# Experts' second layer with the slots stationary, in three float32r passes

### What does this kernel compute?

```python
C = int(1.25 * T / E)                 # 2048 tokens, 16 experts: 160 slots each
probs = softmax(tokens @ gate_w.T);  expert_idx = argmax(probs)
mask = one_hot(expert_idx, E); locations = cumsum(mask, 0) - 1; mask = mask * (locations < C)
sec_mask = mask[:, :, None] * one_hot(locations, C)
dispatch = einsum('tec,td->ecd', sec_mask, tokens)      # 16 x 160 x 256
h = relu(einsum('ecd,edh->ech', dispatch, w1))          # w1: 16 x 256 x 1024
expert_out = einsum('ech,ehd->ecd', h, w2)              # w2: 16 x 1024 x 256
ans = einsum('tec,ecd->td', probs[:, :, None] * sec_mask, expert_out)
```

### Which lines change?

It does five things. `outward` makes the slots' h stationary and streams w2, 256 columns, each operand split into a high and a low float32r part, in three products (high x high, low x high, high x low); the output comes out with slots on partitions, so `back` and its copies go. Of the 160 slots 128 go this way; the last 32 of four experts share one tile of rows for loading, normalising, transposing, the second layer (`outward_rest`, plain float32, 32-column stationaries side by side) and the scatter. ACT makes the high parts, DVE the low ones, of w2 and of h. Slots have ten buffers in place of three, w2 eight in place of four, and weights of experts 1 and 2 are loaded during attention. Dummy products before the first expert are 130 + 8 + 8 + 8 in place of 120. To make room, tiles of the attention stage and of the experts share memory in another way (left out below).

```diff
-WR = 4
+WR, W2R = 4, 8
+GE = 4
+REST = CAP - P
+NX = 10
...
+        w2_late = tuple(cut([FT, D]) for _ in range(4))
...
+        xd = cut([NX, REC])
+        xd_rest = cut([E // GE, REC])
...
+        w2_parts = tuple(sb(f"w2_{part}", [P, 2, FT, D], F32R) for part in ("high", "low"))
+        cut, again = carver("region_m", 2 * (KD * F + FT * D))
+        w_slot1 = (cut([KD, F]), cut([FT, D]))
+        w_slot2 = (cut([KD, F]), cut([FT, D]))
+        w1_s, w2_s = zip(w_slot0, w_slot1, w_slot2, w_slot3)
+        w2_s = w2_s + w2_late
...
-            def load_w(e):
-                s = e % WR
-                if e == 1:
+            def load_w1(e):
+                if e == 3:
                     sp.wait_ge(pv_pe, NU * B)
-                elif e in (2, 3):
-                    sp.wait_ge(st_pe, 3 * NU * B)
                 elif e >= WR:
                     sp.wait_ge(h_pe, 3 * (e - WR + 1))
-                sp.dma_start(w1_s[s], w1[e].rearrange("(k p) f -> p k f", p=P)).then_inc(w1_in[s], 16)
-                if e >= WR:
-                    sp.wait_ge(y_pe, e - WR + 1)
-                sp.dma_start(w2_s[s], w2[e].rearrange("(j p) d -> p j d", p=P)).then_inc(w2_in[s], 16)
+                for k in range(KD):
+                    sp.dma_start(w1_s[e % WR][:, k], w1[e, k * P:(k + 1) * P, :]).then_inc(w1_in[e % WR], 16)
+
+            def load_w2(e, halves=(0, 1)):
+                if 4 <= e < W2R:
+                    sp.wait_ge(st_pe, 3 * NU * B)
+                elif e >= W2R:
+                    sp.wait_ge(y_rest_pe, e // GE - 1)
+                for i in halves:
+                    j = i * FT // 2
+                    sp.dma_start(w2_s[e % W2R][:, j:j + FT // 2], w2[e, j * P:(j + FT // 2) * P, :].rearrange(
+                        "(j p) d -> p j d", p=P)).then_inc(w2_in[e % W2R], 16)
+
+            def load_ahead(i):
+
+                e, i = 1 + i // 4, i % 4
+                if e == 1 and i == 0:
+                    sp.wait_ge(stack_in[PAIRS - 1], STACKED)
+                    sp.wait_ge(pj_pe, 10 * PAIRS)
+                    sp.wait_ge(pj_act, 8 * PAIRS)
+                    sp.wait_ge(split_ok, 2 * G * PAIRS)
+                if i < 2:
+                    sp.dma_start(w1_s[e][:, i], w1[e, i * P:(i + 1) * P, :]).then_inc(w1_in[e], 16)
+                else:
+                    load_w2(e, (i - 2,))
...
-            load_w(0)
+            load_w1(0)
+            load_w2(0)
...
+                if T - AHEAD_AT in range(8):
+                    load_ahead(T - AHEAD_AT)
+            load_w1(3)
+            for e in (3, 4):
+                load_w2(e)
...
             def load_x(e):
-                if e >= 3:
-                    sp.wait_ge(final_out[(e - 3) % 2], 32 * ((e - 3) // 2 + 1))
-                sp.dma_start(xd[:, e % 3], slots[e * CAP:(e + 1) * CAP, :].rearrange("(j p) r -> p j r", p=HALF)
-                             ).then_inc(xd_in[e % 3], 16)
-            for e in range(3):
+                if e >= NX:
+                    sp.wait_ge(final_out[e % 2], 16 * ((e - NX) // 2 + 1))
+                sp.dma_start(xd[:, e % NX], slots[e * CAP:e * CAP + P, :]).then_inc(xd_in[e % NX], 16)
+
+            def load_rest(g):
+                src = slots.rearrange("(e c) r -> e c r", c=CAP)[GE * g:GE * (g + 1), P:CAP, :]
+                sp.dma_start(xd_rest[:, g], src).then_inc(xd_rest_in[g], 16)
+            load_x(0)
+            load_rest(0)
+            load_x(1)
+            load_w2(5)
+            load_x(2)
+            load_x(3)
+            load_rest(1)
+            load_w2(6)
+            for e in range(4, NX):
                 load_x(e)
-            load_w(2)
-            load_w(3)
+            load_w2(7)
+            load_rest(2)
+            load_rest(3)
             for e in range(E):
                 if e + WR < E:
-                    load_w(e + WR)
-                if e + 3 < E:
-                    load_x(e + 3)
+                    load_w1(e + WR)
+                if e % GE == GE - 1 and e + GE < E - GE:
+                    for i in range(GE):
+                        load_w2(e + GE + 1 + i)
+                if e + NX < E:
+                    load_x(e + NX)
...
                 pool.wait_ge(yo_ok, e + 1)
-                for j in range(2):
+                pool.indirect_dma_start(
+                    out=out_rows, out_offset=bass.IndirectOffsetOnAxis(
+                        ap=xd[:, e % NX, D + 3:REC].bitcast(U32), axis=0),
+                    in_=yo[:, e % 2, :], in_offset=None, bounds_check=TOK - 1, oob_is_err=False
+                ).then_inc(final_out[e % 2], 16)
+                if e % GE == GE - 1:
+                    g = e // GE
+                    pool.wait_ge(yo_rest_ok, g + 1)
                     pool.indirect_dma_start(
                         out=out_rows, out_offset=bass.IndirectOffsetOnAxis(
-                            ap=xd[:, e % 3, j, D + 3:REC].bitcast(U32), axis=0),
-                        in_=yo[:, e % 2, j, :], in_offset=None, bounds_check=TOK - 1, oob_is_err=False
-                    ).then_inc(final_out[e % 2], 16)
-            pool.wait_ge(final_out[0], 32 * (E // 2))
-            pool.wait_ge(final_out[1], 32 * (E // 2))
+                            ap=xd_rest[:, g, D + 3:REC].bitcast(U32), axis=0),
+                        in_=yo_rest, in_offset=None, bounds_check=TOK - 1, oob_is_err=False
+                    ).then_inc(final_rest_out, 16)
...
             def turned(e):
                 act.wait_ge(xdT_pe, e + 1)
-                copy(xdT.rearrange("p k c -> p (k c)"), bank[0][:, 0:KD * CAP]).then_inc(xdT_ok, 1)
-
+                copy(xdT[:, (e // GE) % 2, :, e % GE, 0:P],
+                     bank[0][:, 0:KD * P].rearrange("p (k c) -> p k c", k=KD)).then_inc(xdT_ok, 1)
+
+            def turned_rest(g):
+                act.wait_ge(xdT_rest_pe, g + 1)
+                for k in range(KD):
+                    last = copy(xdT[:, g % 2, k, :, P:CAP],
+                                bank[7][:, k * P:(k + 1) * P].rearrange("p (j c) -> p j c", j=GE))
+                last.then_inc(xdT_rest_ok, 1)
+
+            def w2_high(e, i):
+                if i == 0:
+                    act.wait_ge(w2_in[e % W2R], 32 * (e // W2R + 1))
+                    if e >= 2:
+                        act.wait_ge(y_pe, e - 1)
+                j = i * FT // 2
+                copy(w2_parts[0][:, e % 2, j:j + FT // 2, :], w2_s[e % W2R][:, j:j + FT // 2, :]).then_inc(w2_high_ok, 1)
+
+            act.wait_ge(st_pe, 3 * NU * B)
+            for i in range(2):
+                w2_high(0, i)
             turned(0)
+            turned_rest(0)
             for e in range(E):
-                for i in (0, 2):
+                if e + 1 < E:
+                    w2_high(e + 1, 0)
+                for i in range(3):
+                    n = min(3, FT - 3 * i)
                     act.wait_ge(h_pe, 3 * e + i + 1)
-                    n = 3 if i == 0 else 2
-                    act.activation(hT[:, 3 * i:3 * i + n, :].rearrange("p f c -> p (f c)"),
-                                   bank[1 + i][:, 0:n * CAP], ACT.Relu).then_inc(h_act, 1)
+                    if i == 0 and e >= 1:
+                        act.wait_ge(y_pe, e)
+                    if i == 0 and e % GE == 0 and e >= GE:
+                        act.wait_ge(y_rest_pe, e // GE)
+                    made = bank[1 + i][:, 0:n * CAP].rearrange("p (f c) -> p f c", f=n)
+                    act.activation(h_rest[:, 3 * i:3 * i + n, e % GE, :], made[:, :, P:CAP], ACT.Relu
+                                   ).then_inc(h_rest_ok, 1)
+                    act.activation(h_parts[0][:, 3 * i:3 * i + n, :], made[:, :, 0:P], ACT.Relu).then_inc(h_act, 1)
+                    if i == 0 and e + 1 < E:
+                        w2_high(e + 1, 1)
                 if e + 1 < E:
+                    if (e + 1) % GE == 0:
+                        turned_rest((e + 1) // GE)
...
-                act.wait_ge(y_pe, e + 1)
-                copy(yT.rearrange("p k c -> p (k c)"), bank[4][:, 0:KD * CAP]).then_inc(yT_ok, 1)
...
             def normalise(e):
-                dve.wait_ge(xd_in[e % 3], 16 * (e // 3 + 1))
-                if e >= 1:
-                    dve.wait_ge(xdT_pe, e)
-                for j in range(2):
-                    last = dve.tensor_scalar(xdn[:, j, :], xd[:, e % 3, j, 0:D], xd[:, e % 3, j, D:D + 1],
-                                             xd[:, e % 3, j, D + 1:D + 2], ALU.subtract, ALU.mult)
-                last.then_inc(xdn_ok, 1)
+                dve.wait_ge(xd_in[e % NX], 16 * (e // NX + 1))
+                if e >= 2:
+                    dve.wait_ge(xdT_pe, e - 1)
+                dve.tensor_scalar(xdn[:, e % 2, :], xd[:, e % NX, 0:D], xd[:, e % NX, D:D + 1],
+                                  xd[:, e % NX, D + 1:D + 2], ALU.subtract, ALU.mult).then_inc(xdn_ok, 1)
+
+            def normalise_rest(g):
+                dve.wait_ge(xd_rest_in[g], 16)
+                if g >= 1:
```

(210 more changed lines are left out.)

5 lines of the change are left out of this document (3 added, 2 removed).

### What did one profiled run look like?

The page is one execution under the profiler, slowest core; times in us unless marked ns, Lnnn a source line. Parts: engine busy times, 40 slices in busy tenths (PEclk is TensorE's granted clock), DMA queues, the critical chain, the costliest instruction groups (busy, mean ns, idle before and its releaser), DMA issues.

```text
span 463.8 us, 8780 instructions
## 1 busy us (share of the span) xinstructions
PE 415.2 (90%) x3463; PEld 351.1 (76%) x3482; DVE 235.5 (51%) x627; ACT 149.1 (32%) x309; POOL 159.9 (34%) x236
## 2 busy tenths in 40 slices
PE   7999989797997899888988897799999999999991
PEld 6898568445754676576656687799999999999990
DVE  4679566786669785988774433112211132112210
ACT  1211421343746275635455521022112111122210
POOL 3636551262447444444544520101221111211122
PEclk9899999989999999999989989889999999999997
DMA  8940163556015500460101106695876787866100
GB/s 255 314 106 1 46 170 103 182 150 172 4 48 158 162 24 27 133 185 26 49 13 38 43 21 204 184 349 165 282 251 208 221 285 253 275 211 219 27 15 11
DMA packets 53112, 64.83 MB, mean 140 GB/s; under 512 B 5212, under 2 KB 47981, under 8 KB 53072
## 3 DMA queue, kind: packets, MB, share of 16 engines
q1 hardware_dynamic: 50080, 60.09, 41.5%
q0 software_dynamic: 2304, 3.85, 2.6%
q10 hardware_dynamic: 688, 0.33, 0.3%
HBM read 42.87 MB, written 9.51 MB: 113 GB/s over the span
## 4 chain that ended last, share of the span: by engine, by line
PE 63%; DVE 17%; DMA 6%; issue 5%; POOL 3%; ACT 3%; SPq 2%; DVEq 0%; POOLq 0%; ACTq 0%
PE bank L1207 14%; PE bank L1231 13%; PE bank L1011 4%; PE bank L1097 3%; PE bank L1122 3%; PE bank L1017 2%; PE bank L933 2%; DVE mx L751 2%; PE bank L943 2%; PE bank L894 2%; PE bank L1110 2%; DMA region_q<-slots 2%; PE bank L1076 2%; DVE x3n L789 2%; PE bank L1042 2%
## 5 line engine op out<-in xcount | busy, mean ns | idle before, releaser
L485 POOL DMA_INDIRECT out_dram<-region_q x32 | 29.1, 910 | 136.9 <-DVE region_q L871 132.0
L439 POOL TENSOR_SCALAR_AFFINE_SELECT pT<-pT 128x256 f32<-128x256 f32 (+1 forms) x96 | 47.8, 512 | 54.4 <-ACT pT L558 53.6
L862 DVE TENSOR_SCALAR region_q<-region_q 80x256 f32<-80x256 f32 x32 | 11.7, 405 | 103.0 <-DMA region_q<-slots 101.5
L558 ACT ACTIVATE pT<-bank 128x512 f32<-128x512 f32 x96 | 55.4, 598 | 25.7 <-PE bank L1076 15.0
L504 ACT ACTIVATE region_q<-bank 128x320 f32<-128x320 f32 (+1 forms) x40 | 18.8, 469 | 102.5 <-PE bank L1231 63.6
L751 DVE TENSOR_REDUCE mx<-bank 128x2 f32<-128x512 f32 x64 | 42.7, 682 | 2.9 <-PE bank L1042 2.9
L1231 PE MATMUL bank<-region_q,region_k 128*128 128x160 f32 x256 | 36.4, 301 | 0.0
L1207 PE MATMUL bank<-region_q,region_k 128*128 128x160 f32 x256 | 36.1, 300 | 0.0
L1207 PEld LDWEIGHTS bank<-region_q,region_k 128*128 128x128 f32 x256 | 35.2, 190 | 0.0
L1231 PEld LDWEIGHTS bank<-region_q,region_k 128*128 128x128 f32 x256 | 35.0, 190 | 0.0
L605 ACT ACTIVATE region_q<-bank 128x480 f32<-128x480 f32 (+1 forms) x32 | 16.1, 504 | 57.2 <-PE bank L1207 57.2
(11 more groups left out here) (156 smaller groups left out, 847.0 us busy)
## 6 DMA issues: line engine op xcount, KB each, us to landing
region_k<-in_L_ffn_w_dram SPq DMA_DIRECT2D x16, 1024.0 KB, 7.6
region_w<-in_L_ffn_w_dram SPq DMA_DIRECT2D x8, 1024.0 KB, 6.9
region_v<-in_L_ffn_w_dram SPq DMA_DIRECT2D x8, 1024.0 KB, 5.3
region_q<-parts SPq DMA_DIRECT2D x48, 128.0 KB, 2.4
region_k<-parts SPq DMA_DIRECT2D x48, 128.0 KB, 2.4
slots<-blank SPq DMA_DIRECT2D x1, 2600.0 KB, 15.9
region_q<-slots SPq DMA_DIRECT2D x16, 162.5 KB, 2.5
xs<-in_x_dram SPq DMA_DIRECT2D x4, 512.0 KB, 5.3
```

The source lines that it names most:

```text
L439: pool.affine_select(out=view, in_=view, compare_op=ALU.is_ge, fill=0.0, base=0, pattern=[[0, heads], [1, P]], channel_multiplier=-1).then ...
L485: pool.indirect_dma_start(out=out_rows, out_offset=bass.IndirectOffsetOnAxis(ap=xd[:, e % 3, j, D + 3:REC].bitcast(U32), axis=0), in_=yo[: ...
L558: act.activation(pT[:, n % 6, :], bank[2 + n % 2], ACT.Exp, scale=1.0 / D ** 0.5).then_inc(exp_ok, 1)
```

### What were the times without the change?

| what | value |
|---|---|
| median of three runs | 472.23 us (471.32 to 475.78) |
| profiled execution: its own time | 465.52 us |
| profiled execution: span | 463.8 us |
| PE busy, weight loads busy | 415.2 us (90%), 351.1 us (76%) |
| DVE, ACT, POOL busy | 235.5, 149.1, 159.9 us |
| DMA moved | 64.83 MB, mean 140 GB/s |

### Faster or slower?

New time over old: 0.9533, so faster.

| kernel | median us | runs | profiled span us | clock |
|---|---|---|---|---|
| before, runs beside the change | 471.77 (467.53 to 475.78) | 4 | 463.8 | 0.971 |
| the change | 448.02 (446.5 to 451.09) | 4 | 449.3 | 0.965 |

The ratio is 0.9533, 95% interval 0.9445 to 0.9622: faster by 4.7%. The profiled execution of the kernel before took 465.52 us, 6 us less than its median, and that of the change 451.09 us, 3 us more than its median.

The account below looks back on a forecast made before the run. TensorE was taken to bound the experts: 14.6 us saved there plus 2 at the end, less 1 each for waits, start and early weight loads, net 13.6 us. Forecast 459 us, range 450 to 469.

Parts of the forecast that it names:

- TensorE is the bound: In the experts TensorE sets the pace, busy for a whole 10 us stretch while DVE works 2.2 us and ACT 1.9.
- The DMA engines, forecast at 270 GB/s and a share of 0.82: Weight loads in the experts would need 270 GB/s, a share of 0.82, so DMA should not take over.
- The saving of the experts as sixteen times the saving of one, 0.91 us: TensorE's work per expert falls from 9.46 to 8.55 us, 0.91 us less, 14.6 us over sixteen experts.
- 24 float32r products at 2.87 us: Experts' second layer: 4.39 us become 24 float32r products of 256 columns, 2.87 us as in the retention stage.
- The packed products at 1.05 us an expert: Second layer of the last 32 slots: 4.2 us per four experts, 1.05 us each, scaled from attention products by columns.
- Waits for the splits, 1 us: In the experts, h's last low part is ready near when TensorE asks for it; 1 us in all allowed.
- The strongest counter-case: Splits queued in order on ACT and DVE hold TensorE back 2 us an expert: 18 us more, 490 us; slower 0.08.
- The end, 2 us less: The kernel's end loses a copy, transposes and one of two scatters, saving 2 us.
- The start, 1 us more: Before the first expert, waiting for a second load and more copies costs about 1 us more.
- Early weight loads in the attention, 1 us more: Loading expert weights early, during attention, may cost 1 us.

### Why was the prediction too small?

The time went from 471.77 to 448.02 us, ratio 0.9533 (0.9445 to 0.9622). The main cause is less work for TensorE in the experts, where it sets the pace before and after: an expert took 8.44 us in place of 9.46, 16.3 us over sixteen. Between the first and the last product of the experts 155.2 us became 134.6, 20.6 us less, made up as follows:

- **The float32r products: 9.4 us.** With the second layer in plain float32, everything else as changed, the kernel took 458.42 us, the experts 144.0 and one expert 9.02.
- **The orientation with the packing of the last 32 slots: 7.0 us**, which is 9.46 less 9.02, sixteen times. In float32 the second layer costs the same either way (4.39 us before, 3.46 + 0.90 after); what goes is the 0.44 us of transposes to the output. The two were not tried apart.
- **A granted clock of 0.50 in the first expert of the kernel before: 3.0 us.** Its first layer took 7.60 us, in the changed kernel 4.58.
- **One stop of TensorE for slots in the kernel before: 0.7 us**, at 372 us. The changed kernel had none.
- The last 0.5 us are small differences in transposes and at the last expert.

The end of the kernel gave 3.7 us and the start took back 2.5.

The forecast was 459 us, 13.6 us less than the kernel before; the two profiled executions differ by 21.8 us behind the attention. Point by point:

- **TensorE is the bound: right.** It had no gap in ten microseconds of the experts before or after, and its work changed by what the time changed. With four slot buffers in place of ten the kernel took 448.82 us, and with nothing sent behind the packed load of the last slots 448.23 us. The DMA engines, forecast at 270 GB/s and a share of 0.82, moved 251 GB/s at 0.74 in such a stretch.
- **The saving of the experts as sixteen times the saving of one, 0.91 us: this step failed.** It made 14.6 us, and 20.6 were measured. The saving of one expert was read in the steady middle and was too small by 0.11 us (the packed products below). Whatever the stage holds beside sixteen periods was put at nothing: sixteen times 9.46 are 151.4 us, and the experts of the kernel before took 155.2. Most of these 3.8 us are the clock of 0.50 in the first layer of expert 0, after TensorE had been busy for only 1.27 us of the four before, and the 0.7 us of waiting for slots. With the dummy products of the change alone added to the kernel before, that layer took 4.61 us; but that kernel's execution stopped for slots three times, 1.25 us in all, and its median of 467.90 us showed no gain over 467.35. With four slot buffers the slow spell fell on expert 0 of the changed kernel too (6.27 us). So the 3.0 us of the clock belong in part to this pair of executions and not to the change. The Trainium skill's page "TensorE: Matmul & The Clock Gate" (Part 1: The HAM clock gate) says that TensorE runs at 1.2 GHz after idling and at 2.4 GHz once busy; the trace agrees, with a granted clock of 0.50 (the lower level) and then 1.00.
- **24 float32r products at 2.87 us: right to the digit.** The duration was taken from the same kind of product in another stage of the same kernel. Eight plain float32 products of the same 256 columns took 3.46 us, so a float32 product cost 432 ns and three float32r ones 359 ns. The Trainium skill's page "FP8 and Floating Point Precision" (TensorE Precision Notes) has true float32 as four passes through the array; the trace comes near it, with 3.6 times one float32r product.
- **The packed products at 1.05 us an expert: 0.90 measured** (3.59 us a group of four). Scaling the attention's products by columns overstated them. With a first layer longer by 0.05 us on average an expert came to 8.44 us, not 8.55: 1.8 us over sixteen.
- **Waits for the splits, 1 us: none in the changed kernel.** Over the experts DVE worked 71.0 us and ACT 63.3, 4.4 and 4.0 an expert, where about 5 were estimated, and the chain of waits stayed on TensorE. The strongest counter-case (slower because the splits, queued in order, hold TensorE back) did not come about: without any split the experts are longer by just the 0.59 us that the products cost. Its mechanism is real all the same. With three megabytes of weights loaded behind the first slots in place of ahead of them, the slots of expert 2 landed late, DVE's low parts queued behind their normalisation, and one expert lost 1.4 us.
- **The end, 2 us less: 3.7 measured** (10.6 to 6.9 us).
- **The start, 1 us more: 2.5 measured** (4.4 to 6.9 us from the first slot load to the first product). The packed last slots landed 5.0 us after issue, 4.7 and 4.9 in two other profiles. With nothing sent behind them they took 3.9 us, so about 1 us is the neighbours' and the rest its own; as four separate loads they took 4.7 us.
- **Early weight loads in the attention, 1 us more: open.** That stage ended at 293.6 and 297.1 us in two profiles, of the kernel before and of the same with more dummy products, and at 295.0 to 301.5 us in six of the changed kernel and its variants. A cost of some microseconds can neither be shown nor ruled out from so few; this was not tried by itself.

Behind the attention the forecast had 14.6 us. Added to it: 3.8 (beside the periods) + 1.8 (period) + 1 (waits) + 1.7 (end) - 1.5 (start) make 21.4 us, near the 21.8 of the profiles. The two medians differ by 23.7 us. The medians of the unchanged kernel beside the different kernels of this study were 471.77, 467.35, 469.04 and 469.99 us, so 2 us more or less between medians are not to be explained. Against the other three the variants that left the experts as they are (four slot buffers, packed load alone, packed load in four) gained 18.5, 20.8 and 20.3 us. The forecast of 13.6 us was too small by any of these, and how far it missed is partly chance.

### What carries over to other kernels?

Read the period of a steady stage for its price, but compare it, times its count, with the length of the whole stage: what is left over (here 3.8 us, a slow clock at the start and a stop for slots in the middle) can be won or lost by a change. A float32 layer that bounds TensorE can be had for less as three float32r products where two other engines have room for the splits; here they went from about 20% to about 54% busy, and the splits cost no time as long as the slots came early. Choose which operand is stationary so that the product comes out as its consumer wants it: with the packing that took 7.0 us of transposes off TensorE, against 9.4 us for the cheaper products. A load that gathers four short pieces in one instruction can be slow on a path where the first product waits for it. Where in a queue of loads the big ones stand matters too, as a load behind them is issued late.

### What did the hardware show that was not expected?

The load of 4 x 32 rows of 1,040 bytes from DRAM took 3.9 us alone, while 128 such rows in one piece landed in 2.0 us; the DMA engines' mean share was 0.25 to 0.30 during it. The Trainium skill's page "DMA: Bandwidth & Descriptors" (Why a DMA increments its semaphore by 16 and not by 1) says that a DMA is spread over the largest number of engines up to 16 that divides the slowest dimension of both sides; for a source of 4 x 32 x 260 that would be 4 of 16, and the share of a quarter agrees. That the shape is the cause was argued, not isolated: split in four, with loads behind it, it still took 4.7 us from the first issue, no less than the single load in one of the other profiles (4.7 us).

The granted clock falls to 0.50 for some 6 us near the end of the attention: at 298 to 304 us in the kernel before, at 292 to 298 in the changed one, and at 300 to 306 with four slot buffers. It is not tied to this place: it also fell for 3 to 7 us at 92, 232 and 270 us in the kernel before and at 118, 155 and 227 in the changed one. Before each of the three falls near the end TensorE had stood partly idle, but idle time alone did not foretell them. In the changed kernel a gap of 1.8 us ahead of 289.8 us was followed by the fall, and another gap of 1.8 us ahead of 306.3 us was not: the clock stayed at 1.00. These spells may be one reason why single profiles of the attention differ by some microseconds; this was not isolated.
